# Late steps of a ratio attention: first pair's sums, then the denominators two steps ahead, then the second pair's sums

## The chip, the cores and the metric

The program runs on the 8 cores of one Trainium2 chip. No core talks to another: each computes 256 of the 2 x 1024 tokens of the result, and the keys and values it needs, from its own copy of the inputs. All is float32. The metric is the device time of one execution in microseconds, that of the slowest core. In what follows a "step" is a step of the second attention, numbered 0 to 31.

## The reference

```python
def reference(x, ...):
    x = x + attn_a(layernorm(x))      # banded relative attention, 16 heads of 64
    x = x + ffn(layernorm(x))
    x = x + attn_b(layernorm(x))
    x = x + ffn(layernorm(x))         # the same weights again
    return x

def attn_b(x):                        # 16 heads of 8
    q, k, v = split(x @ w_qkv + b_qkv)
    q, k = elu(q) + 1, elu(k) + 1
    attn_num   = einsum('bhid,bhjd->bhij', rope(q), rope(k))
    attn_denom = einsum('bhid,bhjd->bhij', q, k)
    out = einsum('bhij,bhjd->bhid', attn_num / attn_denom, v)
    return out @ w_out + b_out
```

The numerator and the denominator of the second attention are both inner products over 8 features, and each weight is their quotient, without a softmax. So every denominator has to be inverted one by one: 16 heads x 1024 keys x 257 queries on each core (256 own tokens and the one before them, which the last feed-forward part needs).

## The kernel before

The kernel's parts run one into another: first attention (two halves of 512 tokens), first feed-forward part, keys, values and queries of the second attention, its 32 steps, its output projection, and the last feed-forward part on the core's own tokens. The change lies in the steps of the second attention.

A step n is one group of four heads (a "quad") and one block of 128 keys (`SCHEDULE`). It has four pieces of work:

- `den(n)` on TensorE (line 991): the four heads' denominators, keys on the partitions and 257 queries along the row. Four matmuls, each over 32 of the 128 rows of the array (heads of 8 features, masked queries). Three heads go to the banks 5, 6 and 7, the fourth to bank 0 or 1 by turns. `den(n)` waits until ScalarE has read the three banks of step n-1 (`ln_done`), and until VectorE has read the fourth bank of step n-2 (`r_dve`).
- the inverses: ScalarE takes three heads by `log(n)` (Ln, line 1420, PSUM to SBUF) and `inverse(n)` (Exp of the negative, line 1425, in place; signals `r_act`); VectorE takes the fourth by `divide(n)` (reciprocal, line 1775; signals `r_dve`). Steps 7 and 8 (`ALL_ACT`) are ScalarE's alone.
- `z(n)` on TensorE (line 1014): for each head, the inverses times the 64 products of rotated key and value features. Pair 0 is heads 0 and 1 into bank 2, pair 1 is heads 2 and 3 into bank 4; each matmul takes 64 of the array's columns. The sums of a quad's steps add up in these two banks. `PHASES` are the stretches that add up in one go: steps 0 to 2, 3 to 5, 6 to 13, 14 to 18, 19 to 23 and 24 to 31. So steps 14, 19 and 24 each begin a phase, in the same two banks.
- at a phase's end ScalarE copies the two banks to SBUF (`copy_sums`, line 1435, a copy for each bank; signals `z_ev`). The first `z` of the next phase waits for the copy of its bank. In ScalarE's program the two copies stand between `log(n)` and `inverse(n)` of the step n that is two after the phase's last one: behind Ln(15), Ln(20) and Ln(25). GpSimd makes from them what `output(pair)` multiplies with the output weights (line 1032, four matmul records); outputs stand behind `z` of the steps 16, 17, 22, 23, 27 and 28.

The heads are so placed that `r_act(n)` covers heads 0, 1 (pair 0) and 2, and `r_dve(n)` covers head 3, which belongs to pair 1.

Each float32 matmul shows as two records on TensorE, so `den` is a row of x8 and `z` a row of x8. TensorE executes its program in the order in which it is written. For the late steps, n from 10 to 31, that order is `den(n + 2)`, `z(n)`, and an output where one is due; ahead of it stand `den(11)` and `z(9)`. ScalarE's order is Ln(n), Exp(n), Ln(n+1), ..., VectorE's is reciprocal(n), reciprocal(n+1), ...

The last step has its own order on ScalarE: Ln and Exp of two heads (`r_act` reaches 32), then Ln and Exp of the third (33), for which pair 1 of `z(31)` waits. VectorE then reads the sums of the last quad directly (line 1868).

Of the kernel before, what the change touches and what calls it, by code (L numbers as in the profile page):

```python
# [41 lines left out]
STEPS_B = QUADS * BLK  # L42
# [26 lines left out]
ALL_ACT = (7, 8)  # L69
# [98 lines left out]
def need(eng, semaphore, n):  # L168

    if n > 0:  # L170
        eng.wait_ge(semaphore, n)


def program(nc, ins, out_dram, xn_dram, rel_dram, rotated_dram):
    ctx = ExitStack()
    with ctx:
# [257 lines left out]
        EARLY = len(SCHEDULE)  # L434
        SCHEDULE += [(quad, pos) for quad in range(QUADS) for pos in range(EARLY_POS if quad in EARLY_QUADS else 0, BLK)]
        PHASES = [(0, EARLY_POS), (EARLY_POS, 2 * EARLY_POS)]
        for quad in range(QUADS):
            first = PHASES[-1][1]
            PHASES.append((first, first + (LATE_POS if quad in EARLY_QUADS[:2] else BLK)))
        PHASE_ENDS = [end - 1 for _, end in PHASES]  # L440
        QUERY_TURN = EARLY_QUADS + (QUADS - 1,)

        def phase_of(n):

            return next(i for i, (first, end) in enumerate(PHASES) if first <= n < end)

        def recips(n):

            return r_early[:, n % EARLY_SLOTS] if n < EARLY else r_late[:, (n - EARLY) % LATE_SLOTS]

        def fourth_bank(n):

            return FOURTH.get(n, 1) if n < EARLY + 2 else n % 2

        def keys_for(n):

            return 1 + sum(SCHEDULE[n][1] >= pos for pos, _ in KEY_POS[1:])

        def weights_for(n):

            quad, pos = SCHEDULE[n]
            return 1 + EARLY_QUADS.index(quad) if n < EARLY else 1 + quad + (quad > 0 or pos >= KEY_POS[2][0])

        def divided(n):

            return n - sum(k < n for k in ALL_ACT)

        def feature_weights(n, r):

            quad, pos = SCHEDULE[n]  # L470
            if n < EARLY:
                return wf_early[EARLY_QUADS.index(quad)][:, r, pos].rearrange("p a d -> p (a d)")
            return wf_late[quad][:, r, pos - (EARLY_POS if quad in EARLY_QUADS else 0)].rearrange("p a d -> p (a d)")
# [272 lines left out]
        def _(pe):  # L746
            t = nc.tensor
# [229 lines left out]
            def den(n):  # L977

                quad, pos = SCHEDULE[n]
                if keys_for(n) > max((keys_for(k) for k in range(n)), default=0):  # L980
                    t.wait_ge(key_kept, keys_for(n))
                if quad not in [other for other, _ in SCHEDULE[:n]]:
                    t.wait_ge(mq_done, QUERY_TURN.index(quad) + 1)
                bank = fourth_bank(n)
                users = [k for k in range(n) if fourth_bank(k) == bank]
                if users and users[-1] not in ALL_ACT:
                    t.wait_ge(r_dve, divided(users[-1]) + 1)
                need(t, ln_done, n)
                for r in range(ROWG):
                    rows = slice(r * P // ROWG, (r + 1) * P // ROWG)  # L990
                    mm = t.matmul(ps[:, ACT_BANK + r if r < ACT_ROWS else bank, 0:NQ], kT[rows, pos * P:(pos + 1) * P], mq[rows, quad, :],  # L991
                                  start=True, stop=True)
                    if r == (ACT_ROWS - 1 if n < STEPS_B - 1 else 1):
                        mm.then_inc(den_a, 1)
                mm.then_inc(den_d, 1)

            def z(n):

                phase = phase_of(n)
                first, end = PHASES[phase]  # L1000
                if n in (0, EARLY) or weights_for(n) > weights_for(n - 1):
                    t.wait_ge(wf_first if n < EARLY else wf_next, weights_for(n))
                if n not in ALL_ACT and n < STEPS_B - 1:
                    t.wait_ge(r_dve, divided(n) + 1)
                t.wait_ge(r_act, n + 1)
                for pair in range(2):
                    if n == STEPS_B - 1 and pair:
                        t.wait_ge(r_dve, divided(n) + 1)
                        t.wait_ge(r_act, n + 2)
                    if n == first:  # L1010
                        need(t, z_ev, 2 * phase - 1 + pair)
                    for h in range(2):
                        r = 2 * pair + h
                        mm = t.matmul(ps[h * D:(h + 1) * D, Z_BANKS[pair], 0:NQ], feature_weights(n, r), recips(n)[:, r, :],  # L1014
                                      start=(n == first), stop=(n == end - 1))
                    if n == end - 1:
                        mm.then_inc(z_ps, 1)
# [7 lines left out]
            def output(pair):  # L1025

                if pair < NP_ - 2:
                    t.wait_ge(g_done, pair + 1)
                else:
                    t.wait_ge(g_last, pair - NP_ + 3)  # L1030
                for k in range(1, QSEL):
                    mm = t.matmul(x4[:, k, :], g_sb[:, pair % 2, 1 + (k - 1) * P:1 + k * P], wout[:, pair, :], start=False, stop=False)  # L1032
                mm.then_inc(o_ps, 1)
# [124 lines left out]
            key(1)  # L1158
            t.wait_ge(x1_done, 4)
            z(0)  # L1160
            value(1)
            den(6)
            turn_in(2)
            z(1)
            gate_mixed(2)
            turn_mid(1)
            z(2)
            key_mixed(2)
            project(1)
# [18 lines left out]
            OUT_AFTER = {PHASE_ENDS[2 + quad] + after + k: 2 * quad + k for quad, after in ((0, 3), (1, 4), (2, 4)) for k in range(2)}  # L1188
            for n in range(EARLY + 1, STEPS_B):
                if n + 2 < STEPS_B:  # L1190
                    den(n + 2)
                z(n)
                if n in OUT_AFTER:
                    output(OUT_AFTER[n])
            output(NP_ - 2)
# [30 lines left out]
        def _(act):  # L1226
# [129 lines left out]
            def exp_neg(u):  # L1356
                _, n, at = key_rows(u)
                a.wait_ge(b_min, u + 1)
                a.activation(flat(kneg[:, at]), flat(kneg[:, at]), ACT.Exp).then_inc(b_exp, 1)
# [163 lines left out]
        def _(dve):  # L1523
# [215 lines left out]
            def add_bias(u):  # L1739
                _, n, at = key_rows(u)  # L1740
                d.wait_ge(b_kps, u + 1)
                if u == 1:
                    d.wait_ge(b_vps, u + 1)
                need(d, b_t2, min(u, 1))
                d.tensor_tensor(kf[:, at], blocks(k_bank(u, 0, n)), wide_bias(0, n), ALU.add).then_inc(b_k, 1)
                d.wait_ge(b_k, u + 1)
                d.tensor_scalar(kneg[:, at], kf[:, at], 0.0, None, ALU.min).then_inc(b_min, 1)
# [165 lines left out]
```

## Time and profile before

| | |
|---|---|
| median of 3 runs | 219.97 us (219.15, 219.97, 224.4) |
| the profiled execution, device time | 219.22 us |
| its span on the slowest core (core 5) | 217.4 us |
| spans of the 8 cores | 216.2 to 217.4 us |
| granted TensorE clock | 1.000 on seven cores, 0.998 on one |
| busy, share of the span | TensorE 95%, VectorE 73%, ScalarE 64%, GpSimd 49% |

The span goes from the first to the last instruction; 1.8 us of the profiled execution's time lie around it. The rows that follow further down come from the timeline of that execution, on core 5: start and length in microseconds, engine, line of the kernel, operation, what it writes and reads, the array tile it takes (128*64 is 128 rows by 64 columns), and in brackets the idle time of the engine before it with what ended it. Instructions of one line that follow each other are one row with their count; ends of matmuls are modelled, so that one block's end reaches past the next block's start.

### The profile page before, as it was taken

How to read it: one execution, taken by the hardware profiler on the slowest of the kernel's cores; microseconds unless marked ns; L12 is line 12 of the kernel's file. 1: busy time of each engine (PE TensorE's matmuls, PEld its weight loads, DVE VectorE, ACT ScalarE, POOL GpSimd, SP SyncE). 2: the span in 40 equal slices, each digit the busy share in tenths (PEclk: the TensorE clock that was granted, in tenths of full speed). 3: DMA queues.
4: the chain of work that ended last, by engine and by line, in shares of the span. 5: the costliest groups of instructions: out<-in, count | busy, mean ns of one | idle time of the engine just before them, and what ended most of it. 6: DMA issues, size and time to landing. Idle time of an engine off the chain costs nothing.

```text
span 217.4 us, 4886 instructions; the slowest of 8 cores (216.2 to 217.4 us)
## 1 busy us (share of the span) xinstructions
PE 206.7 (95%) x1933; PEld 141.6 (65%) x1933; DVE 158.9 (73%) x266; ACT 138.6 (64%) x240; POOL 106.8 (49%) x148
## 2 busy tenths in 40 slices
PE   7979999899999999999989999999999999999994
PEld 3655566677789976576867788867554454555653
DVE  5664599787622259989978788976587988988743
ACT  2324579786412128998875665667887988998530
POOL 1082359766805915259449139300739454986000
PEclk9999999999999999999999999999999999999999
DMA  5959899940689900000000003300000000000000
GB/s 125 257 194 242 166 283 268 222 80 3 199 180 223 179 1 3 0 3 0 5 0 3 0 22 105 99 0 0 3 0 0 3 0 0 3 0 3 2 0 24
DMA packets 12693, 15.76 MB, mean 72 GB/s; under 512 B 864, under 2 KB 9600, under 8 KB 12288
## 3 DMA queue, kind: packets, MB, share of 16 engines
q1 hardware_dynamic: 12528, 15.37, 29.1%
q8 instruction: 15, 0.25, 0.5%
q10 hardware_dynamic: 144, 0.09, 0.3%
q14 instruction: 6, 0.05, 0.1%
HBM read 12.50 MB, written 2.97 MB: 71 GB/s over the span
## 4 chain that ended last, share of the span: by engine, by line
PE 72%; DVE 9%; ACT 9%; POOL 5%; issue 3%; DMA 2%; DVEq 0%; ACTq 0%
PE ps L876 13%; PE ps L1014 12%; PE ps L991 9%; PE ps L868 6%; PE ps L815 6%; PE ps L818 5%; PE ps L834 5%; PE ps L843 2%; PE ps L1032 2%; PE ps L782 2%; DMA x_tok<-in_x 2%; ACT kt L1267 1%; POOL sm L579 1%; POOL arena L673 1%; DVE sm L1611 1%
## 5 line engine op out<-in xcount | busy, mean ns | idle before, releaser
L1775 DVE RECIPROCAL arena<-ps 128x257 f32<-128x257 f32 x23 | 40.0, 1768 | 6.7 <-PE ps L991 6.7
L876 PE MATMUL ps<-wvo,arena 128*128 128x128 f32 x256 | 31.3, 278 | 0.0
L876 PEld LDWEIGHTS ps<-wvo,arena 128*128 128x128 f32 x256 | 29.4, 192 | 2.6 <-issue 1.5
L579 POOL TENSOR_TENSOR sm<-sm,mx 128x512 f32<-128x512 f32 x16 | 16.7, 1045 | 22.8 <-DVE mx L1618 22.7
L991 PE MATMUL ps<-xw,kbuf 32*128 32x257 f32 x256 | 22.9, 425 | 0.8 <-ACT arena L1420 0.6
L574 POOL TENSOR_TENSOR rm<-rm,mask 128x512 f32<-128x512 f32 x12 | 14.0, 1191 | 16.2 <-DMA rm<-relative 16.2
L1420 ACT ACTIVATE arena<-ps 128x771 f32<-128x771 f32 x22 | 17.9, 814 | 4.1 <-PE ps L991 3.9
L1611 DVE TENSOR_TENSOR sm<-ps,rm 128x512 f32<-128x512 f32 x16 | 17.3, 1079 | 4.4 <-POOL rm L574 2.1
L1425 ACT ACTIVATE arena<-arena 128x771 f32<-128x771 f32 x22 | 18.6, 846 | 0.5
L584 POOL TENSOR_TENSOR pr<-pr,rtot 128x512 f32<-128x512 f32 x16 | 16.7, 1042 | 3.7 <-DVE rtot L1626 3.7
L1288 ACT COPY arena<-ps 128x512 f32<-128x512 f32 x16 | 9.4, 586 | 14.1 <-PE ps L868 14.1
L818 PEld LDWEIGHTS ps<-xT,band 128*128 128x128 f32 x64 | 12.1, 190 | 9.2 <-issue 6.5
L815 PE MATMUL ps<-xT,band 128*128 128x512 f32 x32 | 17.9, 643 | 0.1
L1631 DVE COPY arena<-ps 128x512 f32<-128x512 f32 x15 | 10.1, 681 | 10.6 <-PE ps L868 10.6
L1267 ACT COPY kt<-ps 64x544 f32<-64x544 f32 x24 | 14.5, 606 | 4.6 <-PE ps L818 4.3
L818 PE MATMUL ps<-xT,band 128*128 128x272 f32 x64 | 17.4, 394 | 0.0
L868 PE MATMUL ps<-pt,xw 64*128 64x128 f32 (+1 forms) x192 | 16.8, 317 | 0.5 <-ACT pt L1278 0.5
L991 PEld LDWEIGHTS ps<-xw,kbuf 32*128 32x128 f32 x256 | 10.4, 183 | 9.6 <-issue 7.5
L868 PEld LDWEIGHTS ps<-pt,xw 64*128 64x128 f32 x192 | 13.5, 187 | 3.7 <-issue 2.0
L1775 DVE RECIPROCAL rm<-ps 128x257 f32<-128x257 f32 x7 | 12.3, 1763 | 2.1 <-PE ps L991 2.1
L834 PE MATMUL ps<-kt,qt 128*32 128x128 f32 x384 | 13.0, 276 | 0.0
L601 POOL TENSOR_TENSOR late<-kbuf,rest_in 128x384 f32<-128x384 f32 (+1 forms) x3 | 2.7, 911 | 20.4 <-DVE kbuf L1757 20.4
(200 smaller groups left out, 408.8 us busy)
## 6 DMA issues: line engine op xcount, KB each, us to landing
rm<-relative SPq DMA_DIRECT2D x12, 256.0 KB, 6.4
xw<-normalised SPq DMA_DIRECT2D x4, 512.0 KB, 10.3
relative<-fbuf SPq DMA_DIRECT2D x6, 264.0 KB, 2.8
rest_in<-in_rest SPq DMA_DIRECT2D x1, 1545.5 KB, 14.3
band<-in_band SPq DMA_DIRECT2D x1, 1028.0 KB, 9.6
xw<-rotated SPq DMA_DIRECT2D x8, 128.5 KB, 2.7
rm<-relative SPq DMA_DIRECT2D x8, 128.0 KB, 4.6
arena<-in_value SPq DMA_DIRECT2D x1, 1024.0 KB, 10.7
```

The costliest lines, as they stand in the source:

```text
L579: g.tensor_tensor(v, v, mx[:, n % 2].unsqueeze(2).broadcast_to([P, CB * 2, WIN]), ALU.subtract).then_inc(sub_done, 1)
L815: t.matmul(ps[:, 0, :], wq[:, p * P:(p + 1) * P], xT[:, HALO + c * CH:HALO + (c + 1) * CH], start=True, stop=True).then_inc(q_ps, 1)
L818: mm = t.matmul(ps[:, key_bank_of(n) + k, 0:KH], wk[:, p * P:(p + 1) * P], xT[:, c * CH + k * KH:c * CH + (k + 1) * KH], start=True, stop= ...
L834: mm = t.matmul(ps[j * SUB:(j + 1) * SUB, 5 + p % 2, k * P:(k + 1) * P].rearrange("p (h w) -> p h w", h=2), qt_bufs[buf][:, q0:q0 + SUB], ...
L868: mm = t.matmul(step_bank(c, v, par)[:, w], xwin[rows, c, win, :], pt[rows, pairs, win * SUB:(win + 1) * SUB], start=True, stop=True)
L876: mm = t.matmul(ps[:, Y_BANKS[c][k // 2], (k % 2) * P:(k % 2 + 1) * P], zh[:, h, k * P:(k + 1) * P], wvo[:, h, :], start=(h == 0), stop=(h ...
L991: mm = t.matmul(ps[:, ACT_BANK + r if r < ACT_ROWS else bank, 0:NQ], kT[rows, pos * P:(pos + 1) * P], mq[rows, quad, :], start=True, stop= ...
L1014: mm = t.matmul(ps[h * D:(h + 1) * D, Z_BANKS[pair], 0:NQ], feature_weights(n, r), recips(n)[:, r, :], start=(n == first), stop=(n == end ...
L1420: a.activation(recips(n)[:, 0:ACT_ROWS, :], ps[:, ACT_BANK:ACT_BANK + ACT_ROWS, 0:NQ], ACT.Ln).then_inc(ln_done, 1)
L1425: a.activation(v, v, ACT.Exp, scale=-1.0).then_inc(r_act, 1)
L1611: d.tensor_tensor(sm[:, p % 2], ps[:, 5 + p % 2, :].rearrange("p (k h w) -> p k h w", h=2, w=WIN), rm[:, c * CB:(c + 1) * CB, 2 * p // HH, ...
L1775: d.reciprocal(recips(n)[:, ACT_ROWS, :], ps[:, fourth_bank(n), 0:NQ]).then_inc(r_dve, 1)
```

## The change

`z` gets an argument, the pairs that it is to do, with both as the default. The waits are dealt out: the wait for the weights and that for ScalarE's inverses belong to pair 0 alone, the wait for VectorE's reciprocal to pair 1 alone. In the late loop, for the steps 10 to 29, `z(n)` is cut in two and `den(n + 2)` stands between the halves. Steps 30 and 31, which have no `den` behind them, do both pairs together as before, pair 1 with its own wait for VectorE.

```diff
-            def z(n):
+            def z(n, pairs=(0, 1)):
 
                 phase = phase_of(n)
                 first, end = PHASES[phase]
-                if n in (0, EARLY) or weights_for(n) > weights_for(n - 1):
-                    t.wait_ge(wf_first if n < EARLY else wf_next, weights_for(n))
-                if n not in ALL_ACT and n < STEPS_B - 1:
-                    t.wait_ge(r_dve, divided(n) + 1)
-                t.wait_ge(r_act, n + 1)
-                for pair in range(2):
+                if pairs[0] == 0:
+                    if n in (0, EARLY) or weights_for(n) > weights_for(n - 1):
+                        t.wait_ge(wf_first if n < EARLY else wf_next, weights_for(n))
+                    t.wait_ge(r_act, n + 1)
+                for pair in pairs:
+                    if pair and n not in ALL_ACT:
+                        t.wait_ge(r_dve, divided(n) + 1)
                     if n == STEPS_B - 1 and pair:
-                        t.wait_ge(r_dve, divided(n) + 1)
                         t.wait_ge(r_act, n + 2)
                     if n == first:
                         need(t, z_ev, 2 * phase - 1 + pair)
@@
             for n in range(EARLY + 1, STEPS_B):
                 if n + 2 < STEPS_B:
+                    z(n, (0,))
                     den(n + 2)
-                z(n)
+                    z(n, (1,))
+                else:
+                    z(n)
                 if n in OUT_AFTER:
                     output(OUT_AFTER[n])
```

Nothing changes in the programs of the other engines, in the banks or in the data. On TensorE the order was, with z0 and z1 for the two pairs: den(n+2), z0(n), z1(n), [output], den(n+3), ... It becomes: z0(n), den(n+2), z1(n), [output], z0(n+1), den(n+3), ...

## Rows read from the trace of the kernel before

**Rows 1.** The page: busy time of two engines; group of reciprocals (busy, mean ns).
```profile
PE 206.7 (95%) x1933; PEld 141.6 (65%) x1933; DVE 158.9 (73%) x266; ACT 138.6 (64%) x240; POOL 106.8 (49%) x148
L1775 DVE RECIPROCAL arena<-ps 128x257 f32<-128x257 f32 x23 | 40.0, 1768 | 6.7 <-PE ps L991 6.7
```

**Rows 2.** Timeline, a plain step: z(12), Ln(14), Exp(14), den(15).
```profile
169.10 1.09 PE L1014 MATMUL ps<-arena,pt 128*64 128x257 f32 x8
169.21 0.81 ACT L1420 ACTIVATE arena<-ps 128x771 f32<-128x771 f32 x1
170.06 0.84 ACT L1425 ACTIVATE arena<-arena 128x771 f32<-128x771 f32 x1
170.14 0.34 PEld L991 LDWEIGHTS ps<-xw,kbuf 32*128 32x128 f32 x8 [0.41 <-issue]
170.17 0.72 PE L991 MATMUL ps<-xw,kbuf 32*128 32x257 f32 x8
```

**Rows 3.** Timeline, first change of phase: z(13), Ln(15), copies, den(16), Exp(15), Ln(16), den(17).
```profile
170.81 1.09 PE L1014 MATMUL ps<-arena,pt 128*64 128x257 f32 x8
170.92 0.81 ACT L1420 ACTIVATE arena<-ps 128x771 f32<-128x771 f32 x1
171.63 0.69 ACT L1435 COPY kt<-ps 128x257 f32<-128x257 f32 x2
171.88 0.72 PE L991 MATMUL ps<-xw,kbuf 32*128 32x257 f32 x8
172.22 0.85 ACT L1425 ACTIVATE arena<-arena 128x771 f32<-128x771 f32 x1
172.97 0.81 ACT L1420 ACTIVATE arena<-ps 128x771 f32<-128x771 f32 x1
173.91 0.72 PE L991 MATMUL ps<-xw,kbuf 32*128 32x257 f32 x8 [0.30 <-ACT arena L1420]
```

**Rows 4.** Timeline, z with an output behind it: z(16), output(0), den(19).
```profile
176.27 1.09 PE L1014 MATMUL ps<-arena 128*64 128x257 f32 x8
177.29 0.71 PE L1032 MATMUL ps<-rest_in,kt 128*128 128x128 f32 x4
177.94 0.72 PE L991 MATMUL ps<-xw,kbuf 32*128 32x257 f32 x8
```

**Rows 5.** Timeline, second change of phase: den(20), den(21), den(22).
```profile
180.24 0.71 PE L991 MATMUL ps<-xw,kbuf 32*128 32x257 f32 x8
...
181.97 0.72 PE L991 MATMUL ps<-xw,kbuf 32*128 32x257 f32 x8
...
183.99 0.72 PE L991 MATMUL ps<-xw,kbuf 32*128 32x257 f32 x8 [0.29 <-ACT arena L1420]
```

**Rows 6.** Timeline, third change of phase, with output(3) in it: den(25), output, den(26).
```profile
189.72 0.71 PE L991 MATMUL ps<-xw,kbuf 32*128 32x257 f32 x8
...
191.38 0.71 PE L1032 MATMUL ps<-rest_in,kt 128*128 128x128 f32 x4
...
192.03 0.72 PE L991 MATMUL ps<-xw,kbuf 32*128 32x257 f32 x8
```

**Rows 7.** Timeline, a block of two z without anything between them, z(6) and z(7).
```profile
158.48 1.96 PE L1014 MATMUL ps<-rm,pt 128*64 128x257 f32 x16
```

**Rows 8.** Timeline, where the late loop begins: Exp(10), z(9), den(12).
```profile
162.20 0.86 ACT L1425 ACTIVATE arena<-arena 128x771 f32<-128x771 f32 x1
...
164.00 1.09 PE L1014 MATMUL ps<-arena,pt 128*64 128x257 f32 x8
...
165.01 0.72 PE L991 MATMUL ps<-xw,kbuf 32*128 32x257 f32 x8
```

**Rows 9.** Timeline, the end: den(31), reciprocal(31), last Exp, last weight loads of z(31).
```profile
201.79 0.71 PE L991 MATMUL ps<-xw,kbuf 32*128 32x257 f32 x8
...
202.60 1.77 DVE L1775 RECIPROCAL arena<-ps 128x257 f32<-128x257 f32 x1 [0.54 <-PE ps L991]
...
204.11 0.42 ACT L1505 ACTIVATE arena<-arena 128x257 f32<-128x257 f32 x1
...
204.64 0.23 PEld L1014 LDWEIGHTS ps<-arena,wvo 128*64 128x64 f32 x4 [0.27 <-DVE arena L1775]
```

## The prediction, made before the changed kernel ran

> **What bounds the kernel now.** I read the page first, for the engines' shares: TensorE is busy for 95% of the span [rows 1]. That alone would say that TensorE is the bound. But the change only reorders TensorE's late steps, so the second view is the timeline of that stretch, block by block, and the question put to it is: what ends the wait ahead of each `den`?
>
> Take a plain step [rows 2]. Ln(14) runs from 169.21 to 170.02. The weights of den(15) load at 170.14, with 0.41 us of idle weight loading ahead of them, and its matmuls start at 170.17. ScalarE's next Ln, that of step 15, starts at 170.92 [rows 3]. So there is a ring: den to Ln 0.75, Ln 0.81, end of Ln to the next den 0.15, together 1.71 us. Successive `den` blocks start at 170.17 and 171.88, which is that 1.71. Exp (0.84) fits between two Ln, in the shade of den.
>
> TensorE by itself would need a little less. From z's start to the block behind it is 1.02 us (176.27 to 177.29), from the output to den 0.65, and from den to z 0.64 (170.17 to 170.81) [rows 2, 3, 4]. So den and z together are 1.66. The plain step is bound by the ring through ScalarE, with only 0.05 us of slack on TensorE. A step with an output is bound by TensorE: 0.64 + 1.02 + 0.65 = 2.31. VectorE's reciprocal of 1.77 us [rows 1] starts about 0.8 us after den(n) and ends 2.6 us after it, while den(n+2) and z1(n) want it 3.4 us after it: it is near its limit by the count, but ends no wait here.
>
> Last, the changes of phase. Behind Ln(15), ended at 171.73, ScalarE makes two copies from 171.63 on (they overlap Ln by 0.10) to 172.32, and only then Exp(15). So Ln(16) comes at 172.97 and den(17) at 173.91 instead of 173.59; 0.3 us of idle TensorE ahead of it [rows 3]. The second change of phase has the same distances, 1.73 and 2.02 [rows 5]. In the third the output covers the copies, 2.31 [rows 6].
>
> **The change, part by part.** The same matmuls are issued, in the same number; no DMA, no other engine's program. Four things can cost or gain.
>
> *What half a z costs.* Two z in one block take 1.96 us against 1.09 for one [rows 2, 7], so four matmul pairs share 1.96 and a pair more costs (1.96 - 1.09) / 2 = 0.435. A whole z up to the next block is 1.02 [rows 4]; a pair alone between blocks of other shapes is then 1.02 - 0.435 = 0.585. The trace shows no lone pair, so the bounds: below, 0.435, if edges cost nothing; above, 1.09 - 0.435 = 0.655, the time to the modelled end of its matmuls. I take 0.585, which comes from the nearest row. Cutting a z by something else thus costs 2 x 0.585 - 1.02 = 0.15 (0 to 0.29).
>
> The Trainium skill, "TensorEngine Tiling (Array Packing)", section Key Properties, says that changing the tiling mode drains TensorE; den is 32*128, z 128*64, output 128*128. The distances agree that edges cost, as a pair inside a block takes 0.435 and the last one more. By "TensorE: Matmul & The Clock Gate", the drain is about 128 cycles; an estimate from it is 0.05 us for each of the two added changes, 0.11 for a cut instead of 0.15, and the sum below would be 2.3 instead of 2.5.
>
> *Plain steps, nothing.* In the new order z1(n-1) and z0(n) stand side by side behind den(n+1), so the block has the old size, 1.02. z0(n) needs Exp(n): Exp(14) ends at 170.90, 0.73 after den(15)'s start [rows 2], and with the 0.12 from Ln's end to the weight load it is usable at 0.85. z0(n) comes up at 0.64 + 0.435 = 1.08 after den, its weights perhaps 0.2 earlier: 0.88. That is a slack of only 0.03 for the weights, 0.23 for the matmul. So the ring remains 1.71, TensorE's share 1.66, and nothing is gained either: den(n+2) still waits for Ln(n+1). If z0 did wait, TensorE's 0.05 of slack would take it first; and a later den moves the next z0 back as well, so that the wait can't grow.
>
> *The loop's beginning.* z0(10) is put ahead of den(12). Exp(10) ended at 163.06 [rows 8], long before, so it runs at once behind z(9), and den(12) starts 0.435 later than 165.01. Ring and TensorE both depend on den, so every later den is 0.43 later. Whether it comes back at the end, where one pair less is left behind den(31), is asked below. +0.43.
>
> *Changes of phase.* This is the costliest edit. z0(14) now stands ahead of den(16), and begins a phase: it waits for the copy of bank 2. That copy comes behind Ln(15), and Ln(15) behind den(15). Counted from den(15): 0.75 to Ln, 0.81 of Ln, less 0.10 of overlap, one copy of about 0.37 (two end within 0.69), 0.14 to the matmul: z0(14) at 1.97, where TensorE would have been free at 0.64 + 0.435 = 1.08. Queued behind the waiting instruction is den(16), and behind den(16) both Ln(16) and reciprocal(16), that is all three engines. den(16) starts at 1.97 + 0.585 = 2.56 after den(15), before 1.71: +0.85. The following den(17) no longer suffers from the late Exp(15), which ends about 2.9 after den(15), before den(16) has its Ln at 3.3; it comes 1.71 after den(16), before 2.03: -0.32. Net +0.53. The second change of phase has the same rows [rows 5] and the same price, +0.53. In the third [rows 6], den, z1, output end at 0.64 + 0.585 + 0.65 = 1.88, so the wait adds only 0.1: den(26) at 2.56 instead of 2.31, +0.25. Together +1.31. The bounds: if the lone pair is 0.435, it is +0.86; if 0.655, +1.52.
>
> *Outputs.* Each output now stands between z1(n) and z0(n+1) and cuts the block. Five of six do so outside a change of phase, where TensorE is the bound: 0.64 + 0.585 + 0.65 + 0.585 = 2.46 instead of 2.31. 5 x 0.15 = +0.75 (0 to 1.45).
>
> *The end.* After den(31) one pair less is to be done, so TensorE would win 0.435 back. But before, pair 1 of z(31) loads its weights at 204.64, 0.11 after the last Exp ended at 204.53, and that Exp stands 2.74 after den(31); the reciprocal ends at 204.37 [rows 9]. ScalarE's chain from den(31) sets the end, to which TensorE arrived at just about the same moment. So whatever den(31) loses is lost: no return.
>
> The sum: 0.43 + 1.31 + 0.75 = +2.5 us. With the bounds of the lone pair: from 0.43 + 0.86 = +1.3 to 0.43 + 1.52 + 1.45 = +3.4. Against the profiled execution that is 219.22 + 2.5 = 221.7. The median of the runs shown is 0.75 above that execution; the three that lie close together (219.15, 219.22, 219.97) average 219.45, and I put the forecast on these: 221.9 us, 1.1% slower.
>
> **The rivals.** (a) *The pair before den fills idle time and nothing else happens.* If TensorE were freed from the ring, eleven plain steps would drop from 1.71 to 1.66 and the two idle stretches of 0.3 would close: -0.55 - 0.6, about -1.1 us, 218.3. For it speaks that TensorE does idle there [rows 3]; against it, that den(n+2) waits for the same Ln as before, and that the filling work, z0 of a phase's first step, is just what isn't ready. It decides if den follows den at 1.66. It ends on the other side.
>
> (b) *The waits of the phases don't bite*, only beginning and outputs do: +0.43 + 6 x 0.15 = +1.3, 220.8. This would need that den gets past the waiting z0, or that the copies come earlier; TensorE's order is against it.
>
> (c) *z0 waits for Exp in every step.* My slack for the weights is 0.03. If the load and its wait cost 0.15 beyond TensorE's slack in each of 20 steps, 3 us come on top: +5.5, 225, over 2% slower. Against it: a delayed den moves all of the ring, and z0 with it.
>
> (d) *Edges are dearer*: the upper bound, +3.4, 222.9.
>
> **How the numbers follow.** Chances: my forecast 0.66, (a) 0.09, (b) 0.10, (c) 0.05, (d) 0.10. The likeliest case reaches by its bounds from +1.3 to +3.4, thus 220.7 to 222.9. The range takes in (b), (d) and the 0.5 that the median stood above the average: 220.5 to 223.4. It leaves (a) and (c) out, and what else is under 2 in 10. A measurement of this kernel tells about 2%, 4.4 us, from no change: so within 2% 0.93, slower by more 0.06 (case c and a part of d), faster by more 0.01.
>
> **What would show it.** In the timeline after: den(12) about 0.43 us later than before relative to z(9); plain steps at 1.71; den(15) to den(16) and den(20) to den(21) at 2.56, with 0.9 us of idle TensorE ended by a copy of line 1435, and 1.71 behind each; steps with an output at 2.46 with x4 rows of line 1014 on both sides of it; den(31) 2.5 us later, with the end following it. The forecast is wrong if the plain step moves off 1.71, if den(16) isn't late, or if a lone pair costs much more or less than 0.585.

## The result, and the profile after

| | before | after |
|---|---|---|
| median of 10 runs each | 219.45 us | 222.54 us |
| ratio, 95% interval | | 1.0138 (1.0116 to 1.0159) |
| profiled execution, device time | 219.22 us | 221.46 us |
| its span on the slowest core | 217.4 us | 219.6 us |
| start of den(11) to start of den(31), slowest core | 38.44 us | 40.99 us |
| start of den(31) to the end of the span | 15.6 us | 15.6 us |

The change makes the kernel slower by 1.4%, 2.5 to 3.5 us by the interval. That is less than 2%, but clear of noise. Medians of runs a few minutes apart differ, so the ratio is the better number; it leaves out slow runs, which stand some us above the rest (three of the ten before, two of the ten after) and which the medians count.

The fifth row of the table is the yardstick for all that follows. It is read from the starts of two `den` blocks in the timeline (line 991), 163.35 and 201.79 before, 163.04 and 204.03 after. In the two profiled executions it is the same to 0.04 us on all eight cores, whereas the start of den(11) lies anywhere from 162.2 to 163.4 us. The yardstick is 2.55 us longer after the change.

Timeline after, the beginning of the late loop; it answers to [rows 8]. The lines of ScalarE's and VectorE's code have moved: Ln is 1423 now, Exp 1428, the copies 1438, the reciprocal 1778.

```profile
163.04 0.72 PE L991 MATMUL ps<-xw,kbuf 32*128 32x257 f32 x8
163.69 1.52 PE L1014 MATMUL ps<-arena,pt 128*64 128x257 f32 x12
...
165.14 0.72 PE L991 MATMUL ps<-xw,kbuf 32*128 32x257 f32 x8
165.79 1.09 PE L1014 MATMUL ps<-arena,pt 128*64 128x257 f32 x8
165.91 0.81 ACT L1423 ACTIVATE arena<-ps 128x771 f32<-128x771 f32 x1 [0.41 <-PE ps L991]
...
166.87 0.72 PE L991 MATMUL ps<-xw,kbuf 32*128 32x257 f32 x8
```

z(9) and the first pair of z(10) are one block of twelve records. den(12) comes 2.10 us after den(11), where it was 1.66, and ScalarE idles 0.41 us ahead of Ln(12) for it. From den(12) to den(13) it is 1.73 again.

Timeline after, the first change of phase; it answers to [rows 3]. den(15) is the first row, den(16) the one at 172.86, den(17) the one at 174.58:

```profile
170.29 0.72 PE L991 MATMUL ps<-xw,kbuf 32*128 32x257 f32 x8
170.94 0.65 PE L1014 MATMUL ps<-arena,pt 128*64 128x257 f32 x4
171.05 0.81 ACT L1423 ACTIVATE arena<-ps 128x771 f32<-128x771 f32 x1
171.76 0.65 ACT L1438 COPY kt<-ps 128x257 f32<-128x257 f32 x2
172.27 0.65 PE L1014 MATMUL ps<-arena 128*64 128x257 f32 x4 [0.68 <-ACT kt L1438]
172.28 0.87 ACT L1428 ACTIVATE arena<-arena 128x771 f32<-128x771 f32 x1
172.86 0.72 PE L991 MATMUL ps<-xw,kbuf 32*128 32x257 f32 x8
...
173.62 0.81 ACT L1423 ACTIVATE arena<-ps 128x771 f32<-128x771 f32 x1 [0.48 <-PE ps L991]
173.67 5.20 DVE L1778 RECIPROCAL arena<-ps 128x257 f32<-128x257 f32 x3 [0.80 <-PE ps L991]
...
174.58 0.72 PE L991 MATMUL ps<-xw,kbuf 32*128 32x257 f32 x8
```

This is the main reading. The first pair of z(14) starts at 172.27, released by a copy, after 0.68 us of idle TensorE. The 0.68 counts from the modelled end of the pair before; counted from starts, a pair inside a block takes 0.435, so z(14) could have started at 171.38, 0.9 us earlier, as the prediction has it. den(16) stands behind it and comes 2.57 us after den(15), where it was 1.71. Behind den(16) wait both ScalarE, idle for 0.48 us, and VectorE, idle for 0.80 us. Before, TensorE's idle time at this place was 0.30 us, ahead of den(17).

Timeline after, two steps with an output, den(19) and den(20); it answers to [rows 4]:

```profile
176.30 0.72 PE L991 MATMUL ps<-xw,kbuf 32*128 32x257 f32 x8
176.94 0.65 PE L1014 MATMUL ps<-arena 128*64 128x257 f32 x4
...
177.53 0.71 PE L1032 MATMUL ps<-rest_in,kt 128*128 128x128 f32 x4
...
178.17 0.66 PE L1014 MATMUL ps<-arena 128*64 128x257 f32 x4
178.75 0.71 PE L991 MATMUL ps<-xw,kbuf 32*128 32x257 f32 x8
...
181.21 0.72 PE L991 MATMUL ps<-xw,kbuf 32*128 32x257 f32 x8
```

The output cuts z in two. Each lone pair takes 0.58 to 0.59 us up to the next block (176.94 to 177.53, 178.17 to 178.75), and the step 2.45 to 2.46, where it was 2.31.

Timeline after, the end; it answers to [rows 9]:

```profile
204.03 0.72 PE L991 MATMUL ps<-xw,kbuf 32*128 32x257 f32 x8
...
204.68 2.07 PE L1014 MATMUL ps<-arena,wvo 128*64 128x257 f32 x16
...
206.35 0.42 ACT L1508 ACTIVATE arena<-arena 128x257 f32<-128x257 f32 x1
...
206.91 0.65 PE L1014 MATMUL ps<-arena,wvo 128*64 128x257 f32 x4 [0.16 <-ACT arena L1508]
```

The last pair of z(31) starts 2.88 us after den(31) and waits 0.16 us, from the modelled end of the pair before, for the last Exp. Four pairs at 0.435 stand between 204.68 and it, so TensorE by itself would have started it at 206.42, 0.49 earlier: what the moved pair saves here goes into this wait.

### The profile page after: what moved, and what is told of

Same layout as the page of the kernel before. It is cut to its first block, busy times and chain, and to the rows that moved or that the text cites. A ratio compares the mean times of both kernels' runs of the same rounds, so it can differ in the third digit from the quotient of the medians.

```text
span 219.6 us, 4863 instructions; the slowest of 8 cores (218.9 to 219.6 us)
## 1 busy us (share of the span) xinstructions
PE 208.6 (95%) x1932; PEld 141.2 (64%) x1933; DVE 159.0 (72%) x266; ACT 138.7 (63%) x240; POOL 106.8 (49%) x148
## 4 chain that ended last, share of the span: by engine, by line
PE 70%; DVE 9%; ACT 8%; POOL 6%; DMA 3%; issue 3%; SPq 1%; DVEq 0%; ACTq 0%
PE ps L876 13%; PE ps L1014 13%; PE ps L991 9%; PE ps L868 6%; PE ps L815 5%; PE ps L834 5%; PE ps L818 5%; DMA x_tok<-in_x 3%; PE ps L843 2%; POOL sm L579 2%; PE ps L1032 2%; ACT kt L1270 1%; POOL arena L673 1%; POOL pr L584 1%; POOL rm L574 1%
## 5 line engine op out<-in xcount | busy, mean ns | idle before, releaser
L1014 PE MATMUL ps<-arena 128*64 128x257 f32 x80 | 12.0, 398 | 1.4 <-ACT kt L1438 1.4
```

## The experiments

The theory is that of the prediction: TensorE's program got three kinds of additional time, the pair put ahead at the beginning, three changes of phase, five cut steps with an output, and nothing that gives it back at the end. Its main rival is that the cut costs something in every step. Each kernel below is one edit of the changed kernel or of the one before. The lengths of the late stretch (start of den(11) to start of den(31)) come from their timelines and agreed to 0.04 us over the eight cores of each execution.

| kernel | late stretch, us | expected | ratio to before, 95% interval |
|---|---|---|---|
| before | 38.44 | | |
| after | 40.99 | | 1.0138 (1.0116 to 1.0159) |
| phase_whole | 39.73 | 39.7 | 1.0043 (1.0023 to 1.0062) |
| phase_only | 40.11 | 40.08 | 1.0085 (1.0052 to 1.0118) |
| out_behind | 40.23 | 40.24 | 1.0092 (1.0061 to 1.0122) |
| end_whole | 40.40 | 40.41 | 1.0092 (1.0053 to 1.0132) |
| all_three | 38.54 | 38.54 | 1.0029 (1.0012 to 1.0046) |
| early_copy | 39.29 | 39.5 | 1.0057 (1.0029 to 1.0085) |
| out_in_phase | 38.14 | 38.13 | 0.9991 (0.9970 to 1.0011) |
| best | 38.02 | 38.0 | 1.0008 (0.9985 to 1.0032) |

**phase_whole.** The changed kernel without the cut in the first step of a phase (`WHOLE` is 14, 19, 24):

```diff
+            WHOLE = tuple(first for first, _ in PHASES[3:])
             for n in range(EARLY + 1, STEPS_B):
-                if n + 2 < STEPS_B:
+                if n + 2 < STEPS_B and n not in WHOLE:
                     z(n, (0,))
                     den(n + 2)
                     z(n, (1,))
                 else:
+                    if n + 2 < STEPS_B:
+                        den(n + 2)
                     z(n)
```

> The changed kernel, but with z whole behind den for the steps 14, 19 and 24, the first of a phase. Yardstick: the late stretch, from the start of den(11) to the start of den(31): 38.44 us before, 40.99 after. Theory (the first pair of a phase's first step waits for a copy, with den queued behind it): den(15) to den(16) and den(20) to den(21) back from 2.56 to 1.71, the next interval about 2.1, den(25) to den(26) 1.88; of the three phases' cost of 1.3 us 0.1 is left, the beginning (0.43) and five outputs (0.75) stay: late stretch 39.7, about 1.3 us faster than the change, 1.2 us slower than before. Rival (cutting z costs something in every step, wherever it is): no more than 3 of 20 parts come back, 40.6 or more.

Timeline of this kernel, den(15), den(16) and den(17):

```profile
170.46 0.71 PE L991 MATMUL ps<-xw,kbuf 32*128 32x257 f32 x8
171.11 0.66 PE L1014 MATMUL ps<-arena,pt 128*64 128x257 f32 x4
171.22 0.81 ACT L1426 ACTIVATE arena<-ps 128x771 f32<-128x771 f32 x1
171.93 0.65 ACT L1441 COPY kt<-ps 128x257 f32<-128x257 f32 x2
172.17 0.72 PE L991 MATMUL ps<-xw,kbuf 32*128 32x257 f32 x8 [0.41 <-ACT arena L1426]
...
172.82 1.52 PE L1014 MATMUL ps<-arena 128*64 128x257 f32 x12
...
174.27 0.72 PE L991 MATMUL ps<-xw,kbuf 32*128 32x257 f32 x8
```

den(16) is back at 1.71 and waits for Ln, not for a copy. Three of twenty cuts carried half of the loss: 1.26 of 2.55 us. The rival would have given them back at most 0.4.

**phase_only.** The reverse: the order of before, only z(14), z(19) and z(24) cut (`CUT`).

```diff
+            CUT = tuple(first for first, _ in PHASES[3:])
             for n in range(EARLY + 1, STEPS_B):
-                if n + 2 < STEPS_B:
+                if n in CUT:
                     z(n, (0,))
                     den(n + 2)
                     z(n, (1,))
                 else:
+                    if n + 2 < STEPS_B:
+                        den(n + 2)
                     z(n)
```

> The reverse: order as before, only z(14), z(19) and z(24) are cut, with den(16), den(21) and den(26) between the halves. Theory: +0.53, +0.53 and, as output(3) and a whole z stand ahead of the third, +0.58: late stretch 40.08 us against 38.44 before, 1.6 us slower than before. den(15) to den(16) 2.56, den(16) to den(17) 1.71. Rival (the cut costs in every step): +0.45 at most, 38.9.

The three cuts alone cost 1.67 us. den(15) to den(16) is 2.56, den(16) to den(17) 1.72, and the third change of phase takes 2.89 + 1.72 against 2.31 + 1.72 before. So the same edit costs by where it stands, and the cause is shown from both sides.

**out_behind.** The outputs moved behind the next first pair, ahead of den, all but output(3), which stays behind z(23) (`PHASES[5][0]` is 24, `PHASE_ENDS[4]` is 23):

```diff
                     z(n, (0,))
+                    if n - 1 in OUT_AFTER and n != PHASES[5][0]:
+                        output(OUT_AFTER[n - 1])
                     den(n + 2)
                     z(n, (1,))
...
-                if n in OUT_AFTER:
+                if n == PHASE_ENDS[4]:
                     output(OUT_AFTER[n])
```

> The changed kernel, but the outputs (all but output(3)) moved behind the next step's first pair, directly ahead of den, so that second pair and first pair stand in one block again. Theory (each output cuts the block, 0.15): steps with an output 2.31 instead of 2.46, late stretch 40.24 us, 0.75 less than after. Rival (the additional time of a step with an output is ScalarE's or the output's own wait): unchanged, 41.0.

Timeline of this kernel, the steps of den(19) and den(20):

```profile
177.15 0.72 PE L991 MATMUL ps<-xw,kbuf 32*128 32x257 f32 x8
177.80 1.09 PE L1014 MATMUL ps<-arena 128*64 128x257 f32 x8
...
178.81 0.71 PE L1032 MATMUL ps<-rest_in,kt 128*128 128x128 f32 x4
179.46 0.72 PE L991 MATMUL ps<-xw,kbuf 32*128 32x257 f32 x8
```

z is one block again, the step 2.31, and 0.76 us of the late stretch are back: 0.15 for each of the five cuts. What in the change of array shape takes the 0.15 us no run separates.

**end_whole.** z(29) as a whole behind den(31):

```diff
-                if n + 2 < STEPS_B:
+                if n + 2 < STEPS_B - 1:
                     z(n, (0,))
                     den(n + 2)
                     z(n, (1,))
                 else:
+                    if n + 2 < STEPS_B:
+                        den(n + 2)
                     z(n)
```

> The changed kernel, but z(29) whole behind den(31). den(30) to den(31) falls from 2.46 to 0.645+0.585+0.645=1.88. Theory (ScalarE's last Ln and Exp behind den(31) set the end): the time from den(31) to the end of the span stays 15.6 us, so that 0.58 us are won in the span. Rival (TensorE's rest of z behind den(31) sets the end): this time grows by 0.43 and only 0.15 are won.

Timeline of this kernel, den(31), z(29) to z(31), ScalarE's last work:

```profile
204.47 0.72 PE L991 MATMUL ps<-xw,kbuf 32*128 32x257 f32 x8
205.12 2.89 PE L1014 MATMUL ps<-arena,wvo 128*64 128x257 f32 x24
...
206.79 0.42 ACT L1510 ACTIVATE arena<-arena 128x257 f32<-128x257 f32 x1
```

den(30) to den(31) fell from 2.46 to 1.87, and from den(31) to the end of the span it remained 15.6 us on every core, to the 0.1 us in which spans are given, although TensorE had one pair more behind den(31). So the work that the change moves ahead of den(31) is not given back. ScalarE's chain behind den(31) sets the end, as in the changed kernel, where the last pair waits for Exp; with a whole z more behind den(31), here and before, TensorE gets there at about the same moment.

**all_three.** The three edits together.

> The changed kernel with the three remedies together: z whole behind den for the steps 14, 19 and 24, outputs directly ahead of den, z(29) whole behind den(31). If the three terms are independent and complete, nothing of the 2.5 us is left but some 0.1: late stretch (den(11) to den(31)) 38.54 us against 38.44 before and 40.99 after; the cut of the remaining 16 plain steps costs and gives nothing. Rival (a further cost in the plain steps): clearly over 38.6.

The late stretch is 38.54, 0.10 over before. The terms add up, and the cut of the 16 steps that are left costs and gives next to nothing. No edit takes away the term of the beginning: den(11) to den(12) is still 2.09, 0.43 over before, and den(30) to den(31), without the first pair ahead of it, is 1.87 against 2.31. So the 0.43 is made up only where the pair is moved back. The time is less clean: the ratio, 1.0029 with 1.0012 as its lower end, is at least 0.26 us, over the 0.10 of the late stretch. Where the rest may lie is taken up below.

**early_copy.** TensorE's program as changed; on ScalarE the copy that the first pair waits for moved ahead of Ln:

```diff
-            def copy_sums(phase):
-                for slot in range(2):
+            def copy_sums(phase, slots=(0, 1)):
+                for slot in slots:
...
             for n in range(EARLY + 2, STEPS_B - 1):
+                if n - 2 in PHASE_ENDS[2:-1]:
+                    copy_sums(PHASE_ENDS.index(n - 2), (0,))
                 log(n)
                 if n - 2 in PHASE_ENDS[2:-1]:
-                    copy_sums(PHASE_ENDS.index(n - 2))
+                    copy_sums(PHASE_ENDS.index(n - 2), (1,))
                 inverse(n)
```

> The changed kernel; only on ScalarE the copy of pair 0's sums is moved ahead of Ln (15, 20, 25), where those sums are now ready, as z0(13) has run ahead of den(15); the copy of pair 1 stays behind Ln. This takes away what the first pair of the next phase waits for, with TensorE's order as it is. Theory: the copy ends 1.01 after den(15), z0(14) starts at 1.15 instead of 1.97, Ln(15) ends at 1.72, den(16) at 1.87 instead of 2.56, den(17) 1.73 behind it; den(25) to den(26) 2.46 instead of 2.57. Late stretch 40.99 - 2 x 0.68 - 0.11 = 39.5 us. Rival (den(16) is late for another reason, as the lone pair or ScalarE): 2.5 stays, 40.9 or more.

Timeline of this kernel, den(15), den(16) and den(17):

```profile
169.90 0.72 PE L991 MATMUL ps<-xw,kbuf 32*128 32x257 f32 x8
170.54 0.35 ACT L1438 COPY kt<-ps 128x257 f32<-128x257 f32 x1
170.55 0.65 PE L1014 MATMUL ps<-arena,pt 128*64 128x257 f32 x4
170.80 0.82 ACT L1423 ACTIVATE arena<-ps 128x771 f32<-128x771 f32 x1
171.04 0.65 PE L1014 MATMUL ps<-arena 128*64 128x257 f32 x4
171.50 0.38 ACT L1438 COPY kt<-ps 128x257 f32<-128x257 f32 x1
171.75 0.87 ACT L1428 ACTIVATE arena<-arena 128x771 f32<-128x771 f32 x1
171.76 0.72 PE L991 MATMUL ps<-xw,kbuf 32*128 32x257 f32 x8
...
173.47 0.72 PE L991 MATMUL ps<-xw,kbuf 32*128 32x257 f32 x8
```

z0(14) starts 1.14 us after den(15), not 1.98, and den(16) at 1.86. TensorE's order is untouched, so it is the place of the copy that made it late. The expectation missed the second change of phase: an output stands ahead of it, ScalarE idles there before Ln(20), and the copy runs in that idle time. den(20) to den(21) is 1.72, not 1.87, which gives 0.15 of the 0.2 us that the stretch is below the forecast.

**out_in_phase and best.** Two attempts at something faster than both. The first is the kernel before with output(1) put into the idle time of the second change of phase:

```diff
-                if n in OUT_AFTER:
-                    output(OUT_AFTER[n])
+                if (n in OUT_AFTER and n != 17) or n == 18:
+                    output(OUT_AFTER[n] if n != 18 else 1)
```

> The kernel before, with one edit: output(1) behind z(18) instead of z(17), into the change of phase, where TensorE idles 0.3 us. den(19) to den(20) 1.71 instead of 2.31, den(20) to den(21) 2.31 instead of 1.72, den(21) to den(22) 1.72 instead of 2.02: late stretch 38.13 us, 0.3 less than before, about 219.3. Rival (the idle time is needed by ScalarE anyway): 38.44.

The second has early_copy's ScalarE and this loop on TensorE:

```diff
+            OUT_AHEAD = {17: 0, 19: 1, 23: 2, 24: 3, 28: 4, 29: 5}
             for n in range(EARLY + 1, STEPS_B):
+                if n < STEPS_B - 3:
+                    z(n, (0,))
+                if n in OUT_AHEAD:
+                    output(OUT_AHEAD[n])
                 if n + 2 < STEPS_B:
-                    z(n, (0,))
                     den(n + 2)
-                    z(n, (1,))
-                else:
-                    z(n)
-                if n in OUT_AFTER:
-                    output(OUT_AFTER[n])
+                z(n, (1,) if n < STEPS_B - 3 else (0, 1))
```

> early_copy with outputs directly ahead of den and output(1) put off to den(21), z(29) whole behind den(31). By the same terms: beginning +0.44, den(15) to den(17) 3.60 against 3.75, den(19) to den(22) 1.72+2.31+1.73 against 2.31+1.72+2.02, den(25) to den(27) as before, den(30) to den(31) 1.87 against 2.31. Late stretch about 38.0 us, 0.45 less than before, 3.0 less than after. Rival (terms interact: the copy ahead of Ln delays the ring where the output no longer covers it): 38.4.

Both late stretches came out as worked out, 0.30 and 0.42 us below before. In best, den(20) to den(21) is 2.37 instead of 2.31, since z0(19) waits a little for its copy. Neither time can be told from before: 0.9991 and 1.0008, with intervals of 0.4% and 0.5%. In these profiled executions den(11) starts between 161.7 and 164.0 us on the cores of the one, and between 161.4 and 164.3 on those of the other. The slowest core decides the time, so 0.4 us won behind this point hardly stands out; but 0.42 us would be a ratio of 0.9981, just outside the second interval, so for best some of it is missing in the time. No version was shown to be faster than before.

The spans of all eight cores are on record for every run, and their average doesn't hang on the slowest core. Over the runs that the ratios use it is 216.24 us before, and for the four kernels measured beside it:

| kernel | average span against before, us | late stretch against before, us |
|---|---|---|
| all_three | +0.28 | +0.10 |
| early_copy | +1.09 | +0.85 |
| out_in_phase | -0.28 | -0.30 |
| best | -0.14 | -0.42 |

The averages are good to about 0.05 us. out_in_phase has in its spans just what the timeline says; the other three are 0.2 to 0.3 us longer than that. In the ten profiled executions the rest of the steps and the tail don't differ: from the first den to den(11) it is 43.64 to 43.68 us on every core of every kernel, and from den(31) to the end 15.6. If that holds for the other runs too, the additional tenths lie ahead of the first den, in a part of the program that none of these edits touches. What makes them stays open.

## Why the prediction was right where it was, and what it missed

- **The ring through ScalarE and the plain step at 1.71:** right. The plain steps after are 1.71 to 1.73, as before. The slack of 0.03 us given to the weights of z0 sufficed: all_three, with 16 steps cut, is 0.10 us over before in all. Rival (c) is out.
- **The lone pair, 0.585:** measured 0.58 to 0.59. So rival (d), dearer edges, is out in the timeline, though its 222.9 us lies nearer to the measured median than the forecast does. The lower bound of 0.435 was no real one: with it a z of two pairs would take 0.87, and [rows 4] have 1.02.
- **The estimate from a page:** the Trainium skill, "TensorE: Matmul & The Clock Gate", section "Step-by-step: what each phase is for", gives about 128 cycles for the drain of the array. The estimate worked out from it, 0.11 for a cut, is too small here: out_behind gave back 0.15 for each.
- **Beginning, +0.43:** den(11) to den(12) 2.10 against 1.66, +0.44, read from the timeline; no run takes it away by itself.
- **Changes of phase, 2.56 instead of 1.71 and 1.71 behind it:** 2.57 and 1.72. phase_whole and phase_only show it by taking it away and by doing it alone; early_copy shows that it is the copy's place. In the third, output to z0(24) took 0.76 instead of 0.64, the 0.1 us of wait that was forecast. Rival (b) is out.
- **Outputs, +0.75:** 0.76 by out_behind.
- **The end gives nothing back:** right, by end_whole.
- **VectorE's reciprocal:** the prediction has den(n+2) and z1(n) want it 3.4 us after den(n). That is right for den(n+2); z1(n) stands behind den(n+2) and wants it only at 4.1. Its slack there is larger than was written, and nothing else changes.
- **Rival (a), idle time filled and nothing else:** den(n+2) waits for the same Ln as before, and no plain step moved to 1.66.
- **The sum, +2.5:** the late stretch has +2.55. The step that missed is the last one, from the sum to the time. It put the sum on the average of three times and forecast 221.9, 1.1% slower; the medians differ by 3.1 us and the ratio's interval reaches from 2.5 to 3.5. The late stretch alone stands at its lower end. The average span of the cores tells the same: 219.47 us after, 3.0 to 3.2 more than before had in the two later series (216.46 and 216.24). The two profiled executions don't show it: their average spans are 216.84 and 219.35, 2.51 apart. So some tenths of a microsecond come on top in the time, as in all_three, early_copy and best, and by the stage lengths of the profiled executions they should lie ahead of the first den. The forecast had no term for them, and their cause stays open.

## What to carry to other kernels

Before a piece of work is put ahead of a producer that other engines wait for, look at each wait that it can meet, not only at the usual one: seventeen of twenty moved pairs were ready, the three that began an accumulation waited for a copy, and held up the producer and two engines behind it. A piece of work moved ahead of the head of a latency ring cost its length once at the beginning, 0.44 us, and it didn't come back at the end, since another engine's chain set the end there. Keep what has one array shape in one block: here each cut through z by another shape cost 0.15 us.

## What the runs showed that was not expected

The late stretch of 38 to 41 us, with some 350 TensorE records and four engines handing work to each other, had the same length to 0.04 us on all eight cores of an execution. The part ahead of it differed by up to 2.9 us between cores of one execution (161.4 to 164.3 in best). All of that arises ahead of the first den: from there to den(11) every core of all ten executions took 43.64 to 43.68 us. For a change that touches one stage, the length of that stage in the timeline settles in one execution what 10 runs of the whole kernel don't; what the change does to the whole time is still read from the runs.
